# Expert inputs of the last batch weighted by ScalarE and turned by TensorE, y gated by VectorE

**Profiler page.** How to read it: one execution, slowest core, us unless ns; L and a number is a source line. 1 busy time by engine, 2 the same in 40 slices (tenths; PEclk the granted TensorE clock), 3 DMA queues, 4 the chain that set the end, 5 groups by cost and what they waited for, 6 DMA issues and landing times.

```text
span 436.0 us, 3819 instructions; the slowest of 8 cores (432.6 to 436.0 us)
## 1 busy us (share of the span) xinstructions
PE 328.9 (75%) x1131; PEld 183.7 (42%) x1131; DVE 356.1 (82%) x537; ACT 217.6 (50%) x402; POOL 177.6 (41%) x131
## 2 busy tenths in 40 slices
PE   0888899888979869787898878913268647788776
PEld 0655566455457445444554443410223222233234
DVE  2399256867166777999998999999888899999996
ACT  1367667577238668663865666311035433433430
POOL 2038221488022014364221322251330967677771
PEclk9999999999969969996999999868569969999999
DMA  7900000000000000532534456522006375445200
GB/s 208 315 1 3 24 0 2 0 2 1 0 2 2 0 0 9 106 110 49 83 81 78 82 62 98 110 59 48 0 2 149 107 185 150 115 102 124 65 1 25
DMA packets 14661, 27.88 MB, mean 64 GB/s; under 512 B 1824, under 2 KB 3168, under 8 KB 14256
## 3 DMA queue, kind: packets, MB, share of 16 engines
q1 hardware_dynamic: 13584, 26.96, 27.0%
q10 hardware_dynamic: 1056, 0.67, 0.5%
HBM read 26.94 MB, written 0.69 MB: 63 GB/s over the span
## 4 chain that ended last, share of the span: by engine, by line
DVE 39%; PE 27%; issue 16%; POOL 7%; ACT 5%; DMA 5%; DVEq 0%; SPq 0%; POOLq 0%; ACTq 0%
DVE hst L1715 12%; PE bank L1154 6%; DVE hst L1726 4%; PE bank L1077 4%; PE bank L1069 3%; PE bank L1071 3%; PE bank L1070 3%; DVE m_g L1672 3%; POOL xs L677 3%; DMA BCs<-rows 3%; DVE xs L1707 2%; DVE neg_max L1522 2%; DMA VO<-in_attn_o 2%; PE bank L1116 2%; DVE hst L1576 1%
## 5 line engine op out<-in xcount | busy, mean ns | idle before, releaser
L677 POOL TENSOR_TENSOR xs<-xs,hst 128x512 f32<-128x512 f32 x32 | 41.7, 1302 | 105.8 <-DVE hst L1726 105.8
L1154 PE MATMUL bank<-PT,VO 128*128 128x512 f32 x128 | 66.6, 610 | 2.5 <-ACT PT L792 2.5
L1522 DVE TENSOR_REDUCE neg_max<-bank 128x1 f32<-128x512 f32 x64 | 43.8, 685 | 19.8 <-PE bank L1071 19.1
L840 ACT ACTIVATE Pb<-bank,neg_max 128x512 f32<-128x512 f32 x64 | 44.3, 691 | 29.5 <-DVE neg_max L1522 29.5
L665 POOL TENSOR_TENSOR Pb<-Pb,rsum 128x512 f32<-128x512 f32 x22 | 27.8, 1266 | 59.2 <-DVE rsum L1527 59.2
L1077 PE MATMUL bank<-ident,Pb 128*128 128x128 f32 x256 | 39.9, 279 | 15.1 <-DVE GT_lo L1488 12.0
L1069 PE MATMUL bank<-xnT_hi,GT_hi 128*128 128x512 f32 x64 | 43.9, 686 | 4.7 <-ACT Pb L840 3.1
L1077 PEld LDWEIGHTS bank<-ident,Pb 128*128 128x128 f32 x256 | 31.9, 145 | 33.3 <-issue 26.3
L1715 DVE TENSOR_TENSOR_SCAN hst<-dA,dBx 128x1024 f32<-128x1024 f32 x16 | 42.1, 2631 | 0.0
L792 ACT ACTIVATE PT<-bank 128x512 f32<-128x512 f32 x64 | 38.1, 596 | 5.5 <-PE bank L1077 5.3
L1715 DVE TENSOR_TENSOR_SCAN hst<-bank,dBx 128x1024 f32<-128x1024 f32 x16 | 36.4, 2277 | 0.0
(11 more groups left out here) (236 smaller groups left out, 723.6 us busy)
## 6 DMA issues: line engine op xcount, KB each, us to landing
BCs<-rows SPq DMA_DIRECT2D x26, 512.0 KB, 6.3
Pb<-rows SPq DMA_DIRECT2D x6, 512.0 KB, 5.1
wB<-rows SPq DMA_DIRECT2D x8, 256.0 KB, 5.0
PT<-rows SPq DMA_DIRECT2D x8, 256.0 KB, 6.7
W1T<-in_W SPq DMA_DIRECT2D x1, 1024.0 KB, 8.9
W2T<-in_W SPq DMA_DIRECT2D x1, 1024.0 KB, 12.0
W3T<-in_W SPq DMA_DIRECT2D x1, 1024.0 KB, 14.0
VO<-in_attn_q SPq DMA_DIRECT2D x1, 576.0 KB, 6.7
```

The lines of the kernel that those rows point to most:

```text
L677: pool.tensor_tensor(y[:, 1, :], y[:, 1, :], hst[:, k % 2, 1, :], ALU.add).then_inc(y_added.sem, 1)
L840: act.activation(Pb[:, p % 4, :], lg_bank(f"s{p}", a)[:], ACT.Exp, bias=neg_max[:, p % 4:p % 4 + 1], accum_out=psum_row[:, p % 4:p % 4 + 1 ...
L1154: ins = pe.matmul(YA[:], VO[:, m, h * P:(h + 1) * P], PT[:, h % 2, m, :], start=(h == 0 and m == 0), stop=(h == NH - 1 and m == NT - 1))
L1522: dve.tensor_reduce(neg_max[:, s % 4:s % 4 + 1], lg_bank(f"s{s}", a)[:], AX.X, ALU.max, negate=True).then_inc(max_ready.sem, 1)
```

**Old kernel.**

| | us |
|---|---|
| time, median of 3 runs | 438.04 (437.48 to 438.55) |
| profiled execution, time | 437.83 |
| its span, slowest core | 436.0 |
| VectorE busy | 356.1 (82%) |
| TensorE matmuls busy | 328.9 (75%) |
| ScalarE busy | 217.6 (50%) |
| GpSimd busy | 177.6 (41%) |

**Computes.**

```python
xn = _layernorm(x, axis=-1)
x = x + attn(xn) + fp4_ffn(xn)
xn = _layernorm(x, axis=-1)
x = x + mamba(xn, ln_g, ln_b, ...) + moe(xn)

def mamba(x, ...):                      # per batch, 512 tokens, 256 inner channels
    residual = x
    xi, z = split(layernorm(x) * ln_g + ln_b) @ in_w.T
    xs = silu(conv4(xi) + conv_b)
    xp = xs @ xproj_w.T
    delta = softplus(xp[..., :1] * dt_w + dt_b)
    # 16 states: h = exp(delta * A) * h + delta * B * xs ; y += h * C
    return ((y + xs * D) * silu(z)) @ out_w.T + residual

def moe(x, Wg, W1, W2, W3):
    probs, top_i = top2 softmax of x @ Wg.T
    for e in range(8):
        w_e = sum(probs * (top_i == e))
        out += (silu(x @ W1[e].T) * (x @ W2[e].T)) @ W3[e].T * w_e
    return out
```

**Patch.** In the last batch, ScalarE scales the normed input in token layout (tokens on partitions, `xn2`) by each token's weight, four pieces of 128x128 for each expert; TensorE turns the four pieces into one bank, and ScalarE copies the bank out. The gate weights of the last batch no longer go through DRAM, and GpSimd no longer multiplies there. The gating of y of batch 0 moves from GpSimd to VectorE. The sum of residual and norm is no longer formed: the norm is added to the experts' sum by a product with the identity, and the residual `x1` gets a buffer per batch. The pieces `xw0` to `xw8` are put into the list of the prologue, and `xpad`, `gexp`, `weights` and others change places.

```diff
-TAIL = ("w2", "w1", "w1", "xn2T", "s2_16", "zn", "gates", "g_copy", "s2_17", "b_epi0", "si", "znT",
-        "si", "g_first", "b_epi1", "xmT", "xi", "mg", "g_second", "gexp", "xpad", "w1", "sres", "weights", "w_rows", "taps_1",
-        "wT", "ztanh", "taps_2", "w2", "z", "w3", "w1", "mg", "sz", "taps_3", "w3", "conv_tanh", "w2", "si", "w2", "si", "xs",
-        "mg", "dt", "xp", "dt_abs", "w3", "mg", "w3", "dt_exp", "dt_log", "b_out", "delta", "u")
+TAIL = ("w2", "w1", "w1", "xn2T", "s2_16", "zn", "gates", "g_copy", "s2_17", "b_epi0", "si", "znT",
+        "si", "g_first", "xmT", "xi", "mg", "xpad", "g_second", "b_epi1", "taps_1", "gexp", "w1", "z", "weights", "ztanh", "taps_2",
+        "xw0", "xw1", "w2", "w3", "mg", "sz", "taps_3", "xw2", "w3", "w1", "conv_tanh", "xw3", "w2", "si", "w2", "si", "xs", "mg",
+        "dt", "xp", "dt_abs", "xw4", "w3", "mg", "w3", "dt_exp", "xw5", "dt_log", "xw6", "b_out", "delta", "xw7", "xw8", "u")
...
# SyncE
-            def send_weights(b):
-                ...
-                for e in range(NE):
-                    row = rows_dram[2 * NS + e:2 * NS + e + 1, :].rearrange("(a e) t -> a e t", a=1)
-                    sp.dma_start(wB_tail[:, e:e + 1, :], to_all(row)).then_inc(tail_w_loaded[e // 4], 16)
...
# GpSimd, in weigh(e, b)
-                if b == LAST:
-                    pool.wait_ge(tail_w_loaded[e // 4], 16 * 4)
-                    pool.tensor_tensor(xw_tail[:, e, :], xn2T[b][:], wB_tail[:, e, :], ALU.mult).then_inc(xw_ready.sem, 1)
-                    return
...
-            def gate_y(b):
-                pool.wait_ge(y_added.sem, y_added.now(b, NS))
-                pool.wait_ge(y_summed.sem, y_summed.now(b, NS))
-                pool.tensor_tensor(flat(yz), flat(y), flat(sz), ALU.mult).then_inc(yz_ready.sem, 1)
...
-                    elif kind == "b_pro" and n == "sres":
-                        pool.wait_ge(xn2_ready.sem, xn2_ready.now(b, 1))
-                        pool.tensor_tensor(sum_of(b)[:], x1[:], xn2[:], ALU.add).then_inc(sres_ready.sem, 1)
...
# ScalarE
+                if n.startswith("xw"):
+                    e = int(n[2:])
+                    if e < NE:
+                        if e == 0:
+                            act.wait_ge(weights_ready.sem, weights_ready.now(b, 1))
+                            act.wait_ge(pv_done.sem, pv_done.now(b, NH))
+                        for t in range(NT):
+                            ins = act.activation(xn2_tail[:, e, t * DM:(t + 1) * DM], xn2[:, t, :], ACT.Copy, scale=gl[:, 9, t, e:e + 1])
+                        ins.then_inc(xw_scaled, 1)
+                    if e >= 1:
+                        act.wait_ge(xw_turned, e)
+                        act.activation(xw_tail[:, e - 1, :], YA[:], ACT.Copy).then_inc(xw_copied, 1)
...
# TensorE
+                if n.startswith("xw") and int(n[2:]) < NE:
+                    e = int(n[2:])
+                    pe.wait_ge(xw_scaled, e + 1)
+                    if e:
+                        pe.wait_ge(xw_copied, e)
+                    for t in range(NT):
+                        ins = pe.transpose(YA[:, t * P:(t + 1) * P], xn2_tail[:, e, t * P:(t + 1) * P], ident[:])
+                    ins.then_inc(xw_turned, 1)
...
+                    if k == 0:
+                        pe.matmul(YB[:], ident[:], xn2T[b][:], start=False, stop=False)
...
# VectorE
                     if b == LAST:
                         dve.wait_ge(h1_free.sem, h1_free.now(b, h1_at(b, "xp")))
+                        dve.wait_ge(xw_copied, NE)
                         dve.memset(pair[:, :, 0:1], 0.0).then_inc(decay_zeroed, 1)
...
+            def gate_y(b):
+                dve.wait_ge(y_added.sem, y_added.now(b, NS))
+                dve.wait_ge(y_summed.sem, y_summed.now(b, NS))
+                dve.tensor_tensor(flat(yz), flat(y), flat(sz), ALU.mult).then_inc(yz_ready.sem, 1)
```

More of the change, by code:

```diff
@@ L53 @@
 GATES_PER_STEP = 4
-B_PROLOGUE = (("xn2T", "sres"), ("zn",), ("znT", "gates"), ("xmT", "g_copy"), ("xi", "g_first"), ("xpad", "g_second"),
+B_PROLOGUE = (("xn2T",), ("zn",), ("znT", "gates"), ("xmT", "g_copy"), ("xi", "g_first"), ("xpad", "g_second"),
         ("taps_1", "gexp", "z"), ("taps_2", "ztanh"), ("taps_3",), ("conv_tanh", "weights", "sz"), (), ("xs",), ("dt", "xp"),
@@ L217, in program @@
         h2_uses = ["znT", "xi1", "z1", "dt"] + [f"h2_{k}" for k in range(NU_FIRST)]
-        h1_tail = ["xn2T", "gates", "xi0", "wT", "z0", "xp"]
+        h1_tail = ["xn2T", "gates", "xi0", "z0", "xp"]
         h1, h1_tail, h2 = ({u: i + 1 for i, u in enumerate(us)} for us in (h1_uses, h1_tail, h2_uses))
@@ L347, in program @@
         zn_ready = Sem("zn_ready", 1)
-        sres_ready = Sem("sres_ready", 1)
         h1_full = Sem("h1_full", len(h1_uses))
@@ L387, in program @@
         experts_turned, experts_added, out_product = plain("experts_turned"), plain("experts_added"), plain("out_product")
-        tail_w_loaded = [plain("tail_w_loaded0"), plain("tail_w_loaded1")]
+        xw_scaled, xw_turned, xw_copied = plain("xw_scaled"), plain("xw_turned"), plain("xw_copied")
         t1_full, t1_free = ([plain(f"{n}{i}") for i in range(2)] for n in ("t1_full", "t1_free"))
@@ L440, in program @@
         yaT = xqT
-        x1 = sb("x1", [P, NT, DM])
+        x1 = [sb(f"x1_{a}", [P, NT, DM]) for a in range(NB)]
         stat_b, mom_b = sb("stat_b", [P, NT, 6]), sb("mom_b", [P, 5, NT])
@@ L447, in program @@
         xn2 = sb("xn2", [P, NT, DM])
-        sres = sb("sres", [P, NT, DM])
         xn2T = [sb("xn2T", [P, S]), xn.rearrange("p t d -> p (t d)")]
@@ L495, in program @@
         xw_tail = VO_all.rearrange("p (e s) -> p e s", e=NE)
-        wB_tail = PT.rearrange("p a m n -> p (a m) n")
+        xn2_tail = PT.rearrange("p a m n -> p (a m) n")
         Y_tail = H2
-        sum_of = lambda b: x1 if b == LAST else sres
         E_tail, O_tail = YB, (*LG, *TP)
@@ L566, in send_rows @@
                     sp.wait_ge(h1_free.sem, h1_free.now(b, h1_at(b, "wT")))
-                    if b:
-                        sp.wait_ge(w_loaded.sem, w_loaded.before(b))
                     sp.dma_start(rows_dram[2 * NS:2 * NS + NE, :], w_rows).then_inc(w_saved.sem, 16)
@@ L595, in _ @@
             for b in (NB - 2, NB - 1):
-                if b == LAST:
-                    send_weights(b)
                 send_rows(b)
@@ L640, in weigh @@
                     pool.wait_ge(h2_full.sem, h2_full.now(b, h2[f"h2_{2 * e - 3}"]))
-                elif b:
-                    pool.wait_ge(h2_full.sem, h2_full.before(b))
                 pool.tensor_tensor(xw[:, e % 2, :], xn2T[b][:], wB[:], ALU.mult).then_inc(xw_ready.sem, 1)
@@ L722, in walk @@
                         add_y(NS - 1, b - 1)
-                    elif kind == "b_epi1":
-                        gate_y(b - 1)
-                    elif kind == "b_pro" and n == "sres":
-                        pool.wait_ge(xn2_ready.sem, xn2_ready.now(b, 1))
-                        pool.tensor_tensor(sum_of(b)[:], x1[:], xn2[:], ALU.add).then_inc(sres_ready.sem, 1)
                     elif kind == "b_pro" and n == "u" and b < LAST:
                         weigh(0, b)
-                    elif kind == "b_pro" and n == "taps_2" and b == LAST:
-                        for e in range(NE):
-                            weigh(e, b)
                     elif kind == "s2" and n <= NS:
@@ L903, in b_pro @@
                     act.activation(th[:], th[:], ACT.Exp, scale=-1.0).then_inc(vexp_ready.sem, 1)
+                if n.startswith("xw"):
[10 more added lines that the diff above has]
+                        act.activation(xw_tail[:, e - 1, :], YA[:], ACT.Copy).then_inc(xw_copied, 1)
                 if n == "w_rows":
-                    if b:
-                        act.wait_ge(w_saved.sem, w_saved.before(b))
                     act.wait_ge(h1_full.sem, h1_full.now(b, h1_at(b, "wT")))
@@ L1260, in late_w2 @@
                 q, full, free, count = expert_h2(b, k)
-                if k % 2 == 0:
+                if k % 2 == 0 and b == LAST:
+                    pe.wait_ge(xw_copied, k // 2 + 1)
+                elif k % 2 == 0:
                     pe.wait_ge(xw_ready.sem, xw_ready.now(b, k // 2 + 1))
@@ L1281, in late_w3 @@
                         ins.then_inc(yb_full.sem, 1)
+                    if b == LAST and k == 0:
+                        pe.matmul(YB[:], ident[:], xn2T[b][:], start=False, stop=False)
                 else:
@@ L1547, in a_epi2 @@
                 dve.wait_ge(xres_ready.sem, xres_ready.now(a, 1))
-                if a:
-                    dve.wait_ge(sres_ready.sem, sres_ready.before(a))
-                dve.tensor_tensor(x1.rearrange("p t d -> p (t d)"), tp_bank("x1", a)[:], xres.rearrange("p t d -> p (t d)"),
+                dve.tensor_tensor(x1[a].rearrange("p t d -> p (t d)"), tp_bank("x1", a)[:], xres.rearrange("p t d -> p (t d)"),
                                   ALU.add).then_inc(tp_sem("x1", a), 1)
@@ L1585, in x1_stats @@
```

(20 more changed lines are left out.)

**Predicted.** The last batch's prologue chain (convolution, dt, softplus, u) was taken to set the end, with the VectorE-bound loop behind it untouched. 5.5 - 2.8 - 0.5 = 2.2 us earlier loop start gave 435.8 us, range 431.8 to 438.6.

**Effect.** The kernel now needs 1.6% more time.

The changed kernel is slower: 444.86 us median (444.59 to 445.19, 4 runs) against 437.92 us, ratio 1.0158, 95% interval 1.014 to 1.0175.

The account below looks back on a forecast made before the run.

Parts of the forecast that it names:

- GpSimd's products slow VectorE: Last batch's prologue: beside GpSimd's 13.15 us weighing, VectorE runs at about half speed; six operations at usual lengths return 5.5 us.
- From dt to u: Prologue chain through softplus: 5.5 us of VectorE time won, about 2.8 us paid for two experts' ScalarE pieces at 1.4 us each.
- Ahead of dt about 0.5 us is lost: Prologue before the step-size product: the later W2 product eats the 1 us convolution gain and about 0.5 us more.
- 1 us won at the first convolution tap: Prologue: the first convolution tap no longer waits behind the gate's exponential, perhaps 1 us earlier.
- one hold of 1.7 us: TensorE's queue: W2 product behind the turns of experts 0 and 1; gated product about 1.7 us later, last convolution tap behind it.
- An earlier u starts the loop earlier: End of the prologue: the chain convolution, dt, softplus, u alone sets the loop's start, 2.2 us earlier net.
- The strongest way to the other side: Turns through one bank make ScalarE, TensorE and VectorE wait, 0.8 us per expert, 6.4 us, ending near 442.2; slower: 0.13.

**Why the prediction was wrong.**

The forecast was 435.8 us, 2.2 us faster; the kernel took 444.86 us, 6.9 us slower. The main cause: the turns and copies of experts 0 to 3 stand in the in-order queues of TensorE and ScalarE ahead of the step-size product (dt), and dt starts about 7.9 us later (23.6 us behind the last scan of batch 0 before, 31.5 us after, medians of eight cores). With these four experts' pieces left out the kernel took 436.26 us; with the other four left out instead it took 444.6 us; with all eight kept and moved so that only one turn stands ahead of dt it took 439.54 us, with dt at 23.9 us. All three keep the rest of the change, VectorE's gating of y among it, and dt is early in two of them, so the rest is not what makes dt late.

- **GpSimd's products slow VectorE, and without them it is at full speed: right.** The 128x1024 operation went from 2.18 to 1.23 us and the 128x512 one from 1.63 to 0.69 us; GpSimd's eight products beside them had taken 1.64 us each (13.15 us in all). The Trainium skill's page "SBUF — State Buffer" (section "SBUF: two separate sides") says that GpSimd and a VectorE operation with two SBUF inputs take turns at one pair of ports, each for a whole instruction; the trace agrees with these numbers.
- **From dt to u, the loop's input (step size times convolution output), the change gains 5.5 us of VectorE time and pays 2.8 us of ScalarE time, net 2.7 us: right.** From the start of dt to the end of u it took 351.62 - 335.27 = 16.35 us before and 354.89 - 341.20 = 13.69 us after. A ScalarE piece was priced at 1.4 us and takes 1.65 us (345.50 to 347.15 us).
- **Ahead of dt about 0.5 us is lost: this step failed.** The prediction set 1 us won at the first convolution tap against one hold of 1.7 us, that of the W2 product behind the turns of experts 0 and 1. Between the two profiled cores dt lost 7.1 us, in three holds. First, the gated product (VectorE's product of an expert's W1 and W2 branches) waits 3.92 us for that W2 product, and the last convolution tap comes 3.1 us late. This hold was seen but priced too low: the gated product came 18.0 us behind the last scan of batch 0 in the kernel before, 17.1 with the first four experts' pieces left out (the gain of about 1 us was right), and 21.1 in the changed kernel, so the hold is 4.0 us. TensorE must wait not only for its own turns but for ScalarE, which can scale experts 0 and 1 and copy expert 0 only once the gate weights are there, at 326.35 us; the W2 product starts at 329.92 us. The other two holds were not in the sum. Second, the convolution's tanh stands on ScalarE behind the tanh of a W1 product, which stands on TensorE behind the turns of expert 2: 1.3 us more. Third, xs (the convolution's output) being ready at 338.5 us, dt starts at 341.20 us, because the turns of expert 3 wait for the copy of expert 2, and ScalarE does that copy behind the convolution's tanh and the scaling of expert 3; two W2 products stand between as well: 2.7 us more. The sizes of the single holds are read from the traces; no run took the three apart.
- **An earlier u starts the loop earlier: this step failed too.** With dt early, two other things end the prologue. One is the transfer of the rows of B and C, which starts from the product beside dt: with GpSimd's products simply left out of the kernel before, u is 5.6 us earlier, as foreseen, but VectorE then waits 4.18 us for the rows on the slowest core, and the kernel gains only 1.3 us. The other is the bank through which all eight experts are turned, which the loop needs for its decay factors and VectorE must first prepare by a memset: with the pieces moved behind dt, the memset comes 4.3 us after u. In the changed kernel itself, on the slowest core, the memset waits 1.3 us behind u and the first step another 2.1 us for the rows; five of the eight cores do not wait for the rows. So on the profiled cores the loop's first scan is late by 7.1 us up to dt, gains 2.7 us from there to u, and loses 3.3 us between u and the scan: together 7.8 us (7.12 - 2.66 + 3.33 = 7.79).
- **The strongest way to the other side** was that the turns make the engines wait for each other, 0.8 us at each of eight experts, 442.2 us. The kind was right. But it is not eight equal waits: the four pieces ahead of dt carry the loss, and leaving out the four behind dt changed nothing in the time of the slowest core that can be told from the spread (444.6 against 444.86 us).

Why the changed kernel is 1.2 us ahead at the last scan of batch 0 (1.1 us by the medians of the eight cores) was not tried.

**What to carry to other kernels.**

When work moves to an engine that looks idle, ask what stands behind each new piece in that engine's queue, and in the queues of those that exchange buffers with it; a ping-pong through one bank ahead of a critical product costs the whole round trip. Behind that product the same pieces cost less here (5.3 us came back), but they were not free: they held the bank 4.3 us beyond u. Before counting the gain of a shortened chain, look for the other things that must be ready at its end, here a transfer and a bank: the second latest bounds the gain. And a long transfer that starts from one small product makes that product the one to protect.

**What the runs showed of the hardware.**

**The transfers of the B and C rows are slow at first, with or without GpSimd.** The five loads of 512 KB that SyncE issued one behind the other from 347.24 us moved at 0 to 137 GB/s until about 358 us and then at about 400. The transfer view of the kernel after from 338 to 362 us (the line GB/s has 40 slices of 0.6 us):

```profile
GB/s 0 0 0 0 0 0 0 0 0 0 0 0 0 0 109 0 0 0 24 34 51 137 0 75 96 20 126 38 24 82 75 65 126 416 393 423 396 403 406 399
...
BCs<-rows SPq DMA_DIRECT2D x3, 512.0 KB, 11.9
```

GpSimd is idle all this time, so its products do not cause it; what does is open. The first three loads took 11.9 us to land here (median), 11.2 us in the kernel before beside GpSimd's products, and 10.1 us in that kernel with the products left out, each on its slowest core. The cores differ: in the changed kernel without the pieces of experts 4 to 7, where all eight cores wait for the rows, VectorE's first product with them came 12.5 to 16.9 us after the start of dt. The page "SBUF — State Buffer" of the Trainium skill (section "SBUF: two separate sides") says that engines and transfers do not slow each other at SBUF; that GpSimd's rest did not speed the transfer of the changed kernel agrees with it.

**GpSimd's gating and sum had slowed small VectorE operations too.** Two gate operations of 128x32 that took 1.22 and 1.19 us before, beside GpSimd's gating of y and sum of the norm, took 0.19 us each after; this is the first of them, in VectorE's timeline:

```profile
318.02 0.19 DVE L1545 TENSOR_TENSOR gl<-gl,gs 128x32 f32<-128x32 f32 x1
```

That pays for the 1.23 us of gating that VectorE took over.

**TensorE also ran at a lower clock behind the first waits.** From 325.3 to 329.4 us its matmuls were busy for 0.7 us, and from about 330 to 334 us it ran at about half clock, the lower of its two levels (1.2 of 2.4 GHz), where the kernel before had the full clock from 324 to 350 us. That the wait alone brings the clock down is not shown: behind the next wait, of 3.37 us, the clock was full from 338 to 346 us. Stretches of the kernel after (busy us and count of TensorE's matmuls and weight loads, VectorE, ScalarE and GpSimd, then the granted clock, DMA share, GB/s):

```profile
326.00:328.00 2.00, 0.28 (x3) 0.29 (x4) 1.64 (x5) 1.61 (x6) 0.00 (x0) 1.00 0.00 0
328.00:330.00 2.00, 0.92 (x9) 0.71 (x8) 0.00 (x0) 2.00 (x7) 0.00 (x0) 1.00 0.00 0
330.00:332.00 2.00, 2.00 (x4) 0.78 (x3) 0.40 (x1) 0.96 (x3) 0.00 (x0) 0.56 0.00 0
332.00:334.00 2.00, 2.00 (x7) 1.19 (x6) 2.00 (x4) 0.00 (x0) 0.00 (x0) 0.58 0.00 0
```

and of the kernel before:

```profile
330.00:332.00 2.00, 2.00 (x6) 0.95 (x5) 2.00 (x4) 0.88 (x2) 0.00 (x0) 1.00 0.61 97
```

A W3 product (two instructions) at 331.29 us took 1.91 us there, and the next one 1.02 us at full clock (333.76 us); this stands ahead of the W1 product whose tanh is waited for, and so is part of what made the convolution's tanh late.
